# Stacks of full height in a two-layer attention kernel, and constant products on TensorE in its tail

**Trace summary.** How to read it: one execution, slowest core, us unless ns; L and a number is a source line. 1 busy time by engine, 2 the same in 40 slices (tenths; PEclk the granted TensorE clock), 3 DMA queues, 4 the chain that set the end, 5 groups by cost and what they waited for, 6 DMA issues and landing times.

```text
span 487.0 us, 6375 instructions
## 1 busy us (share of the span) xinstructions
PE 410.8 (84%) x2033; PEld 245.6 (50%) x2033; DVE 342.7 (70%) x784; ACT 265.0 (54%) x494; POOL 97.4 (20%) x220
## 2 busy tenths in 40 slices
PE   3858989998998999969889999699889986755844
PEld 0523736343455666626547667356446652344634
DVE  5588778577787887757869777667776741376663
ACT  2400667454668757565595676565845777321502
POOL 6982100000034300022162100221421003011000
PEclk9865899999999999969989999889989997957976
DMA  7642300312140023021600040205000000300001
GB/s 221 239 134 83 132 2 1 114 66 88 58 140 2 1 72 107 4 86 44 197 2 2 25 152 3 89 3 175 23 0 3 1 3 1 108 0 0 1 1 43
DMA packets 22330, 29.56 MB, mean 61 GB/s; under 512 B 3405, under 2 KB 12437, under 8 KB 22297
## 3 DMA queue, kind: packets, MB, share of 16 engines
q1 hardware_dynamic: 21030, 28.11, 17.8%
q10 hardware_dynamic: 1074, 1.05, 0.7%
q0 software_dynamic: 192, 0.01, 0.0%
HBM read 9.75 MB, written 2.10 MB: 24 GB/s over the span
## 4 chain that ended last, share of the span: by engine, by line
PE 65%; DVE 16%; ACT 10%; issue 5%; POOL 3%; DMA 1%; ACTq 0%; DVEq 0%
PE w_ps L1102 16%; PE m_ps L1259 13%; PE y_ps L1287 11%; PE s_ps L1271 9%; DVE negmax L1019 5%; PE w_ps L1124 4%; DVE stats_last L754 2%; PE m_ps L1102 2%; ACT probs L694 2%; ACT zn L666 1%; PE w_ps L1227 1%; ACT k_sb L634 1%; PE w_ps L1219 1%; ACT x_in L666 1%; PE w_ps L1212 1%
## 5 line engine op out<-in xcount | busy, mean ns | idle before, releaser
L1019 DVE TENSOR_REDUCE negmax<-m_ps 128x1 f32<-128x512 f32 x256 | 170.3, 684 | 72.0 <-PE m_ps L1259 71.0
L694 ACT ACTIVATE probs<-s_ps 128x512 f32<-128x512 f32 x256 | 147.5, 598 | 119.0 <-PE s_ps L1271 118.4
L1259 PE MATMUL m_ps<-k_stack,q_stack 96*128 96x512 f32 x256 | 124.6, 496 | 13.9 <-DVE negmax L1019 10.6
L1271 PE MATMUL s_ps<-q_stack,k_stack 98*128 98x512 f32 x256 | 106.0, 419 | 3.3 <-ACT probs L694 3.3
L1259 PEld LDWEIGHTS m_ps<-k_stack,q_stack 96*128 96x128 f32 x256 | 51.9, 203 | 90.6 <-DVE negmax L1019 63.5
L1287 PE MATMUL y_ps<-probs,v_aug 128*32 128x512 f32 x512 | 73.2, 640 | 0.0
L1271 PEld LDWEIGHTS s_ps<-q_stack,k_stack 98*128 98x128 f32 x256 | 50.0, 197 | 16.1 <-ACT probs L694 9.2
L464 POOL TENSOR_TENSOR newton_last<-rstd_last 128x4 f32<-128x4 f32 x27 | 5.3, 198 | 244.5 <-DVE rstd_last L770 243.1
L1124 PE MATMUL w_ps<-ident,zn 128*128 128x128 f32 x88 | 21.4, 357 | 22.3 <-DVE zn L839 12.0
L1124 PEld LDWEIGHTS w_ps<-ident,zn 128*128 128x128 f32 x88 | 13.4, 170 | 30.3 <-issue 23.3
L1102 PE MATMUL w_ps<-w_hi,at_hi 128*128 128x256 f32 (+1 forms) x78 | 25.1, 335 | 2.5 <-ACT at_hi L639 2.5
(11 more groups left out here) (254 smaller groups left out, 655.4 us busy)
## 6 DMA issues: line engine op xcount, KB each, us to landing
q_stack<-qk_hi SPq DMA_DIRECT2D x32, 128.0 KB
q_stack<-qk_lo SPq DMA_DIRECT2D x32, 128.0 KB
k_stack<-qk_hi SPq DMA_DIRECT2D x32, 128.0 KB
k_stack<-qk_lo SPq DMA_DIRECT2D x32, 128.0 KB
x_res<-in_x SPq DMA_DIRECT2D x4, 512.0 KB, 3.7
out<-x_res SPq DMA_DIRECT2D x4, 512.0 KB, 3.0
x_in<-in_x SPq DMA_DIRECT2D x3, 512.0 KB, 3.7
embw<-in_L_cond_emb_w SPq DMA_DIRECT2D x1, 1024.0 KB, 8.3
```

The costliest lines, as they stand in the source:

```text
L694: act.activation(probs[:, k % 2, j, :], s_ps[j % 2][:, :], ACT.Exp).then_inc(S["exp"], 1)
L1019: dve.tensor_reduce(negmax[:, g % 2, TT * j + t:TT * j + t + 1], m_ps[M_BANK[TT * h + t]][:, :], AX.X, ALU.max, negate=True).then_inc(S["m ...
L1259: pe.matmul(m_ps[M_BANK[TT * h + t]][:, :], qs[g][0:ROWS_SCORE, j, P * t:P * t + P], ks[g][0:ROWS_SCORE, j, :], start=True, stop=True).the ...
L1271: pe.matmul(s_ps[j % 2][:, :], ks[g][0:ROWS_SHIFTED, j, P * c:P * c + P], qs[g][0:ROWS_SHIFTED, j, :], start=True, stop=True).then_inc(S[" ...
```

**Starting point.**

| what | value |
|---|---|
| time, median of 3 (lowest to highest) | 488.67 us (488.58 to 492.45) |
| the profiled execution: its own time, its span | 488.71 us, 487.0 us |
| PE, PE weight loads, VectorE busy | 410.8, 245.6, 342.7 us |
| ScalarE, GpSimd busy | 265.0, 97.4 us |
| granted TensorE clock, mean over the span | 0.905 |
| chain that ended last: PE, VectorE, ScalarE | 65%, 16%, 10% |
| granted clock in 40 slices of 12.2 us, tenths | 9865899999999999969989999889989999957976 |

**Computes.**

```python
# layer 0: softmax attention, 16 heads of 16
xn = layer_norm(x);  q, k, v = heads(xn @ Wq + bq), heads(xn @ Wk + bk), heads((xn @ Wv + bv) * mask)
att = softmax(einsum('bnhl,bmhl->bnmh', q, k) + (1 - mask) * -1e6, axis=2)
y = einsum('bnmh,bmhl->bnhl', att, v)
h = layer_norm(y) * (1 + scale(emb)) + shift(emb)
x = x + silu(h) @ Wo + bo
# layer 1: linear attention
q, k = softmax(q, axis=-1), softmax(where(hidden, -inf, k), axis=2)      # over features, over tokens
y = q @ (k^T v);  h = layer_norm(y) * (1 + scale1(emb)) + shift1(emb)
x = x + silu(h) @ Wo1 + bo1
```

**Patch.** The rows that carry the maxima move from 96 and 97 to 126 and 127. Rows 66 to 125 of each stack are new; they hold 0 in q and 1 in k, so they add 0 to every score. The contraction is then over 126 and 128 rows. In the tail, PE multiplies the constant `ones_two` with itself (512 columns) into the bank of `y_ps`, which nothing reads any more, a set number of times (89 in all) ahead of seven pieces: after the wait for the piece's bank and before that for its data.

```diff
 ROW_MASK = 64
-ROW_MAX = 96
-ROWS_SCORE = 96
-ROWS_SHIFTED = 98
+ROW_PAD = 66
+ROW_MAX = 126
+ROWS_SCORE = 126
+ROWS_SHIFTED = 128
...
+BUSY_TAIL = {('film_a',0):19,('out_a',0):8,('z1t',0):24,('k1t',1):1,('q1t',0):2,('film_c',0):20,('out_c',0):15}
...
             def stack_rows(g):
-                for i, (rows, value) in enumerate(((qs[g][ROW_MASK:ROW_MAX, :, :], 1.0),
-                                                   (ks[g][ROW_MASK:ROW_MAX, :, :], 0.0),
-                                                   (ks[g][ROW_MAX:ROWS_SHIFTED, :, :], 1.0))):
+                for i, (rows, value) in enumerate(((qs[g][ROW_MASK:ROWS_SHIFTED, :, :], 0.0),
+                                                   (qs[g][ROW_MASK:ROW_PAD, :, :], 1.0),
+                                                   (ks[g][ROW_MASK:ROWS_SHIFTED, :, :], 1.0))):
                     pool.memset(rows.bitcast(F32), value).then_inc(stack_set, 1)
...
         def _(pe):
             free = [None] * len(BANKS)
+            def keep_busy(bank, count):
+                for _ in range(count):
+                    pe.matmul(bank[:, :], ones_two[:, :], ones_two[:, :].unsqueeze(1).broadcast_to([P, TT, P]),
+                              start=True, stop=True)
...
                 if free[bank] is not None:
                     pe.wait_ge(*free[bank])
+                if in_tail:
+                    keep_busy(y_ps[0], BUSY_TAIL.get((name, n), 0))
```

**Effect.**

| | before | after |
|---|---|---|
| time, median (lowest to highest) | 490.33 us (488.58 to 492.45, 4 runs) | 483.17 us (483.02 to 483.36, 4 runs) |
| profiled execution: time, span | 488.71, 487.0 us | 483.36, 481.6 us |
| granted clock over the span | 0.905 | 0.938 |
| PE busy | 410.8 us | 425.6 us |
| start of the last copy out of `y_ps`, where the tail begins | 421.93 us | 420.94 us |

The account below looks back on a forecast made before the run. The prediction took PE's successive tail pieces, slowed by the lower clock behind waits, to set the end. Tail gains of 7.7 us less 0.7 us lost gave 7 us, the stacks 2 us: 479.5 us, range 474 to 485 us.

Parts of the forecast that it names:

- The tail as the place, and the clock as the cause: Tail: PE pieces follow one another on the path setting the end, at the lower clock behind waits; gain 7 us.
- The clock stays up in the tail: Tail waits of about 6 us: 19, 24 and 20 constants fill 4.4, 5.5 and 4.6 us, keeping the clock up.
- Three sets of transposes give 0.73 us each, 2.2 us: Tail: four transposes take 1.36 us at the lower clock level, 0.63 us at the upper; three sets gain 2.2 us.
- The output products give 5.5 us: Tail: first halves gain 1.9 us twice, second half of the last product 1.1 us, of the other about 0.6 us.
- The 15 constants ahead of the last product cost 0.7 us: Tail, before the last product: constants take 3.4 us where some 2.7 us are open, so 0.7 us is lost.
- The slow end: Tail: clock low when constants start, each about 0.45 us; three long groups overrun by some 13 us, 502 us in all.
- The full stacks: even odds, 2 us: Head and batch borders: if rows count as work, the clock rises sooner, worth up to 6 us; even odds, 2 us counted.

**Why the prediction came close, and where it was off.**

The change makes the kernel 1.5% faster (ratio 0.985, 0.9822 to 0.9877; 490.33 to 483.17 us) because TensorE spends less time at its lower clock level: in the profiled pair the granted clock over the span rose from 0.905 to 0.938, and from 0.50 to 1.00 over 434 to 437 us, in the tail. Each half does part of it. With the full stacks alone the kernel took 487.32 us, 3.0 us less than before in the same runs; with the constants in the tail alone 486.64 us, 3.7 us less. The forecast was 479.5 us, with 7 us from the tail and 2 us from the stacks: the right way, with the shares off. That the sum came within 4 us is in part luck: the tail gave 4.4 us in the profiled pair, the stacks more than was counted, and the sum started from 488.67 us where four runs have a median of 490.33 us.

*The tail as the place, and the clock as the cause.* This held. The tail went from 65.07 to 60.66 us. It hangs on what the constants are: with the same number of constants contracted over 32 rows in place of 128, the clock fell to 0.50 while PE was busy in 3.00 of 3 us, and the kernel took 492.7 us.

*The clock stays up in the tail.* Mostly. It still fell once, for about 3 us from 428.9 us. Adding six constants ahead of that place did not take the fall away: it moved to the output products, the tail grew to 61.8 us, and the time was 483.49 us.

*Three sets of transposes give 0.73 us each, 2.2 us.* This step failed. The first four of each set took 1.35 to 1.37 us before and 1.30 to 1.46 us after, at the upper level too. The price of 0.63 us was that of transposes whose input, `q_sb`, came from one ScalarE instruction and lay ready as a whole. These wait for VectorE, which finishes one tile of `zn` each third of a microsecond. In the timeline of the kernel after (start, us, what, idle before and releaser):

```profile
427.80 1.38 DVE L841 TENSOR_SCALAR zn<-y,rstd_last,shift_last 128x256 f32<-128x256 f32 x4
428.27 0.14 PEld L1133 LDWEIGHTS w_ps<-ident,zn 128*128 128x128 f32 x1 [2.03 <-DVE zn L841]
428.59 0.14 PEld L1133 LDWEIGHTS w_ps<-ident,zn 128*128 128x128 f32 x1 [0.19 <-DVE zn L841]
428.91 0.51 PEld L1133 LDWEIGHTS w_ps<-ident,zn 128*128 128x128 f32 x2 [0.18 <-DVE zn L841]
```

The chain calls this stretch PE; the loads show that each transpose waits for its own tile. On the chain only four transposes that come second got shorter, 0.85 to 0.44 us.

*The output products give 5.5 us.* Mis-sized. On the chain they fell from 5.42 to 2.55 us in the first layer and from 5.92 to 2.55 us in the last, 6.2 us together. But from the first transpose to the end of the products the last layer gained only 2.06 us (10.59 to 8.53 us) and the first only 1.31 us (10.12 to 8.81 us). Slow products had hidden VectorE's `k_sb` (0.70 us) and `at_lo` (0.70 us) of the second half, and fast ones wait for them: the way from the first transposes to the products on the chain grew by 1.47 us in the first layer and by 1.36 us in the last. These 2.8 us, which the sum left out, and some 1.8 us that the transposes did not give are why the tail gave 4.4 us and not 7; the larger gain of the products and constants that cost nothing made up part of it.

*The 15 constants ahead of the last product cost 0.7 us.* Not in the changed kernel: they end before 474.02 us, while the last part of `at_lo` ends at 474.93 us and sets the pace. In one execution with the constants alone they did cost, running partly at the lower level for 5.03 us.

*The slow end.* The forecast put the overrun of constants at the lower level at 13 us. Its own prices give 10.4 us: 63 constants of 0.45 us against three waits of about 6 us. What was seen of this danger was smaller: with constants over 32 rows, which ran at the lower level for part of the tail, the kernel took 492.7 us.

*The full stacks: even odds, 2 us.* They gave 3.0 us when alone, for the reason given: the rows of a contraction bear on the clock. Cutting the stacks to 66 and 68 rows, with the same scores computed, made the kernel slower (503.24 against 489.33 us, ratio 1.0255), with single score products as long as with full stacks (medians 399 and 397 ns). The places were only half right. At the border of the last batch the clock no longer fell, which gave 1.4 us (26.77 to 25.38 us in the profiled pair); elsewhere single profiles do not tell the gain from scatter. The long low stretch of the head stayed: 0.50 from 36 to 39 us with 96 rows and with 126.

In the kernel before, the clock stood at 0.50 from 426 to 429 us, behind an idle PE, and with constants over 32 rows it fell to 0.50 with PE busy in 3.00 of 3 us. The Trainium skill, in "TensorE: Matmul & The Clock Gate", Part 1, says that the gate follows how busy PE has been of late. The runs agree on idle time, and differ on what "busy" is: with 32 rows, 3.00 of 3 us busy did not hold the upper level.

What stays open: the separate gains, 3.0 and 3.7 us, add up to a little less than the 7.2 us together; where the falls lie in other executions than the profiled ones isn't known. Which of the two score products the height matters more for wasn't tried, nor whether every row counts or only coarser steps of the height, nor whether what the added rows hold has a part.

**What to carry to other kernels.**

Where the granted clock falls although PE looks busy, see over how many rows its products are contracted: rows that add nothing to the result but fill the height cost no time per product here (medians 399 ns short, 397 ns full) and can keep the clock up. Work that only keeps the clock up should be of full height (32 rows did not hold the clock here) and end before the data that it waits beside arrives, since at the lower level it lasts about twice as long (0.43 against 0.23 us for a product of 512 columns in the kernel before). Before pricing a PE piece at the upper level, look whether it waits inside for another engine tile by tile, and which hidden step comes next on the chain once it is fast.

**What the runs showed of the hardware.**

The clock's fall did not need an idle PE: it came with 3.00 of 3 us busy over 32 rows, and with 66 and 68 rows PE stayed at 0.50 for about 14 us of nearly unbroken work. Nor did full height rule a fall out: with the constants alone the clock was 0.54 from 474 to 477 us, with PE busy in 3.00 of 3 us on constants over 128 rows. A fall also moves between executions and with small edits: six more constants shifted it from 428.9 to about 433.5 us, and with the constants alone equal programs took from 484.52 to 488.31 us, where the changed kernel's four runs lie within 0.34 us. In four profiled kernels that are the same up to the tail, the granted clock from 51 to 54 us, where the head's low stretch ends, was 0.60, 1.00, 0.58 and 0.96. The Trainium skill, in "TensorE: Matmul & The Clock Gate", Part 1, says that the warm-up is "run-variable"; these four values agree with it.
